# Sixteen expert blocks computed between the routing steps of the last batch

## The edit

The first 16 blocks that are certain to be full after three batches (a count rounded down by expert) come from a first table, computed on VectorE in the third quad of the last batch, while the last of the rows of batch three are scattered. The scatters of each batch are placed earlier in the following batch so that they are done in time. The 16 blocks have four buffers laid over tensors of the attention stage that are no longer used, one bank for the output, and two halves of two banks for the hidden layer. TensorE alternates: one block step, one routing step, for nine steps, and then seven block steps. The results stay in y_early; ten are scattered before the end of the stage and six at the start of the next. The second table, which leaves out the 16 blocks, is computed in four pieces between the early blocks ten to thirteen. The expert stage has 23 blocks.

```diff
+EARLY = (CHOICES * (N - T) - E * (BLK - 1)) // BLK
+EARLY_SLOTS = 4
+NBLK_LATE = NBLK - EARLY
+LATE_SCATTERS = 6
+EARLY_TABLE_AFTER = 9
...
-SCATTERS = {(2, 4): (0, 1), (2, 5): (2, 3), (2, 6): (4, 5), (2, 7): (6, 7), (2, 8): (8,), (2, 9): (9,),
-            (2, 10): (10,), (3, 4): (11,), (3, 5): (12,), (3, 6): (13,), (3, 8): (14,), (3, 9): (15,)}
+SCATTERS = {(1, 9): (0,), (1, 10): (1,), (1, 11): (2,), (2, 1): (3,), (2, 2): (4,), (2, 4): (5, 6, 7), (2, 5): (8, 9),
+            (2, 6): (10, 11), (2, 7): (12,), (2, 8): (13,), (2, 9): (14,), (2, 10): (15,)}
...
+    hp_e = [ring_max[0], ring_max[1], ring_exp[1], ring_exp[2]]
+    yp_e = ring_max[2][:, 0:BT * C]
+    tp_e = ring_exp[0][:, 0:BLK]
...
+        def load_early(i):
+
+            n = i % EARLY_SLOTS
+            row = sp.value_load(table_early[0:1, 1, i:i + 1], min_val=0, max_val=REGION * E)
+            sp.dma_start(xin_e[n], rows_dram[bass.ds(row, BLK), :].rearrange("(j p) c -> p j c", p=P))\
+              .then_inc(early_rows_in[n], 16)
+            wrow = sp.value_load(table_early[0:1, 0, i:i + 1], min_val=0, max_val=P * (E - 1))
+            sp.dma_start(up_e[n], w_all[bass.ds(wrow, P), 0:w1]).then_inc(early_w_in[n], 16)
+            sp.dma_start(down_e[n], w_all[bass.ds(wrow, P), w1:]).then_inc(early_w_in[n], 16)
+
+        def refill_early(i):
+
+            sp.wait_ge(early_y_ready, i - EARLY_SLOTS + 1)
+            load_early(i)
+
+        def pad_rows(experts_here):
+            for e in experts_here:
+                row = sp.value_load(carry_i[0:1, e:e + 1], min_val=REGION * e, max_val=REGION * e + N)
+                sp.dma_start(rows_dram[bass.ds(row, BLK), :].rearrange("(j p) c -> p j c", p=P), pad[:, :, :])\
+                  .then_inc(padded, 16)
+
+        sp.wait_ge(early_tab_done, 1)
+        for half in range(2):
+            sp.wait_ge(scattered[half], ROWS_STEP * (B - 1))
+        sp.wait_ge(exp_full, (QUADS * B - 1) * NEXP)
+        sp.wait_ge(v_ready, QUADS * B)
+        for i in range(EARLY_SLOTS):
+            load_early(i)
         store_x1(B - 1, 0)
+        refill_early(4)
         load_rows(B - 1, 0)
+        for i in range(5, 8):
+            refill_early(i)
         store_x1(B - 1, 1)
+        refill_early(8)
         load_rows(B - 1, 1)
+        for i in range(9, 13):
+            refill_early(i)
         sp.wait_ge(carry_done, 1)
-
-        for e in range(E):
-            row = sp.value_load(carry_i[0:1, e:e + 1], min_val=REGION * e, max_val=REGION * e + N)
-            sp.dma_start(rows_dram[bass.ds(row, BLK), :].rearrange("(j p) c -> p j c", p=P), pad[:, :, :])\
-              .then_inc(padded, 16)
+        pad_rows(range(0, 3))
+        refill_early(13)
+        pad_rows(range(3, 6))
+        refill_early(14)
+        pad_rows(range(6, E))
+        refill_early(15)
         sp.dma_start(rows_dram[REGION * E:REGION * E + BLK, :].rearrange("(j p) c -> p j c", p=P), pad[:, :, :])\
           .then_inc(padded, 16)
         sp.wait_ge(padded, 16 * (E + 1))
...
+        def scatter_early(i):
+
+            pool.wait_ge(early_y_ready, i + 1)
+            for j in range(BT):
+                pool.indirect_dma_start(y_dram[:, :], bass.IndirectOffsetOnAxis(ap=dest_early[:, i, j:j + 1], axis=0),
+                                        y_early[:, i, j, :], None,
+                                        bounds_check=NOWHERE - 1, oob_is_err=False).then_inc(early_written, 16)
+
+        for i in range(3):
+            scatter_early(i)
         inverse_std(B - 1, 1)
+        scatter_early(3)
         scatter(B - 1, range(JR))
+        scatter_early(4)
         scatter(B - 1, range(JR, 2 * JR))
+        for i in range(5, EARLY - LATE_SCATTERS):
+            scatter_early(i)
         for half in range(2):
             pool.wait_ge(scattered[half], ROWS_STEP * B)
...
+        take_x_early(0)
+        for i in range(EARLY):
+            if i + 1 < EARLY:
+                take_x_early(i + 1)
+            take_hidden_early(i)
+            if i and FLUSH[i - 1:i] == ["y1-"]:
                 gate_exp(B - 1, 0)
-        gate_exp(B - 1, 1)
+            if i and FLUSH[i - 1:i] == ["rl1-"]:
+                gate_exp(B - 1, 1)
+            if i < len(FLUSH):
+                side_job(FLUSH[i], flush_at(FLUSH[i]))
...
+        def early_table():
+
+
+            step = early_tab_step
+            dve.wait_ge(place_step, 3 * 2 * (B - 1))
+            dve.wait_ge(side_free, side_at(B - 1, 1, "rk1-") + 1)
+            dve.scalar_tensor_tensor(out=count[:, :], in0=carry[:, :], scalar=float(1 - BLK), in1=first_row[:, :],
+                                     op0=ALU.add, op1=ALU.subtract).then_inc(step, 1)
...
+        def finish_early(i):
+
+            n = i % EARLY_SLOTS
+            dve.wait_ge(early_rows_in[n], 16 * (i // EARLY_SLOTS + 1))
+            dve.tensor_copy(dest_early[:, i, :], xin_e[n][:, :, C + 1])
+            dve.tensor_scalar(first_e[:, :], xin_e[n][:, :, C + 1], float(N), None, ALU.is_lt).then_inc(early_first_done, 1)
+            dve.wait_ge(early_first_done, i + 1)
+            for j in range(BT):
+                ins = dve.tensor_scalar(x_first_e[:, j, :], xin_e[n][:, j, 0:C], first_e[:, j:j + 1], None, ALU.mult)
+            ins.then_inc(early_x_first_done, 1)
+            dve.wait_ge(early_yp_full, i + 1)
+            dve.tensor_tensor(y_sum_e, yp_e.rearrange("p (j c) -> p j c", c=C),
+                              down_e[n][:, HC * C + HC:].unsqueeze(1).to_broadcast([P, BT, C]), ALU.add)\
+               .then_inc(early_y_summed, 1)
+            dve.wait_ge(early_y_summed, i + 1)
+            dve.wait_ge(early_x_first_done, i + 1)
+            for j in range(BT):
+
+                ins = dve.scalar_tensor_tensor(out=y_early[:, i, j, :], in0=y_sum_e[:, j, :],
+                                               scalar=xin_e[n][:, j, C:C + 1], in1=x_first_e[:, j, :],
+                                               op0=ALU.mult, op1=ALU.add)
+            ins.then_inc(early_y_ready, 1)
...
+                if (b, q, g) == (B - 1, 2, EARLY_TABLE_AFTER):
+                    early_table()
...
+        for n, job in enumerate(FLUSH):
+            for part in range(3 if job == "y1-" else 2 if job[:2] == "rk" else 1):
+                run_side(B, 0, job, flush_at(job), part)
+            if job == "otr1-":
                 for part in range(2):
                     normalise(B - 1, 0, part)
-            for part in range(3 if job == "y1-" else 2 if job[:2] == "rk" else 1):
-                run_side(B, 0, job, flush_at(job), part)
+            if job in ("y1-", "rl1-"):
+                half = 0 if job == "y1-" else 1
+                top_two(B - 1, half)
+                for part in range(2):
+                    one_hots(B - 1, half, part)
+            finish_early(n)
             if job == "y1-":
-                top_two(B - 1, 0)
-                for part in range(2):
-                    one_hots(B - 1, 0, part)
                 for part in range(2):
                     normalise(B - 1, 1, part)
                 gates(B - 1, 0)
             if job == "rl1-":
-                top_two(B - 1, 1)
-                for part in range(2):
-                    one_hots(B - 1, 1, part)
                 gates(B - 1, 1)
-        block_tables()
+        for i in range(len(FLUSH), EARLY):
+            if i - len(FLUSH) < 4:
+                late_table(i - len(FLUSH))
+            finish_early(i)
...
+        def turn_early(i):
+
+            n = i % EARLY_SLOTS
+            pe.wait_ge(early_rows_in[n], 16 * (i // EARLY_SLOTS + 1))
+            if i == 0:
+                pe.wait_ge(max_taken, QUADS * B * NMAX)
+                pe.wait_ge(exp_done, QUADS * B * NEXP)
+            else:
+                pe.wait_ge(early_xt_done, i)
+            for j in range(BT):
+                ins = pe.transpose(tp_e[:, P * j:P * (j + 1)], xin_e[n][:, j, 0:C], ident[:, :])
+            ins.then_inc(early_turned, 1)
+
+        def up_early(i):
+            n = i % EARLY_SLOTS
+            pe.wait_ge(early_w_in[n], 32 * (i // EARLY_SLOTS + 1))
+            pe.wait_ge(early_xt_done, i + 1)
+            if i > 1:
+
+                pe.wait_ge(early_hid_done, HC * (i - 1))
+            for k in range(HC):
+                ins = pe.matmul(hp_e[2 * (i % 2) + k // 2][:, BLK * (k % 2):BLK * (k % 2 + 1)], up_e[n][:, P * k:P * (k + 1)],
+                                xt_e[i % 2], start=True, stop=True)
+                if k % 2:
+                    ins.then_inc(early_hp_full, 1)
+
+        def down_early(i):
+            pe.wait_ge(early_hid_done, HC * (i + 1))
+            if i:
+
+                pe.wait_ge(early_y_summed, i)
+            for j in range(BT):
+                for k in range(HC):
+                    ins = pe.matmul(yp_e[:, C * j:C * (j + 1)], hid_e[:, i % 2, k, P * j:P * (j + 1)],
+                                    down_e[i % EARLY_SLOTS][:, C * k:C * (k + 1)], start=k == 0, stop=k == HC - 1)
+            ins.then_inc(early_yp_full, 1)
+
```

(202 more changed lines are left out.)

## What the kernel has to compute

```python
x = _layernorm(x + attention(x))                      # 4096 tokens of 128
logits = xt @ Wr + br
top_vals, top_idx = jax.lax.top_k(logits, 2)
gate = softmax(where(mask, logits, -inf))
h = relu(einsum('td,edh->teh', xt, W1) + b1)          # 8 experts, hidden 512
y = einsum('teh,ehd->ted', h, W2) + b2
out = einsum('ted,te->td', y, gate)
x = _layernorm(x + out)
```

## The kernel as it stood

| | before |
|---|---|
| median of 3 (us) | 795.44 |
| lowest to highest (us) | 793.77 to 804.99 |
| profiled execution (us) | 794.78 |
| its span (us) | 792.9 |
| TensorE busy (us, share of span) | 679.9 (86%) |
| VectorE busy | 543.5 (69%) |
| ScalarE busy | 447.4 (56%) |
| GpSimd busy | 295.2 (37%) |
| mean granted TensorE clock | 0.909 |

### Its profile

How to read it: one execution, slowest core, us unless ns; L and a number is a source line. 1 busy time by engine, 2 the same in 40 slices (tenths; PEclk the granted TensorE clock), 3 DMA queues, 4 the chain that set the end, 5 groups by cost and what they waited for, 6 DMA issues and landing times. The chain is left out here.

```text
span 792.9 us, 16375 instructions
## 1 busy us (share of the span) xinstructions
PE 679.9 (86%) x5614; PEld 435.1 (55%) x5614; DVE 543.5 (69%) x1462; ACT 447.4 (56%) x942; POOL 295.2 (37%) x391
## 2 busy tenths in 40 slices
PE   3899999799999999999989999999512999999920
PEld 2565555455545555554555554543311999999920
DVE  5888888589998888998878899840440344444435
ACT  3017677466676776667767667687200555555506
POOL 6011242212223644124553221373261345545555
PEclk8559999799999999999999999999755999999975
DMA  3415215404302542330551430010144987787234
GB/s 101 79 30 85 63 20 70 76 3 65 121 5 39 103 65 43 70 94 6 82 104 28 72 95 1 4 40 14 43 138 124 321 234 232 221 227 225 74 141 181
DMA packets 53897, 74.12 MB, mean 93 GB/s; under 512 B 8109, under 2 KB 38575, under 8 KB 53824
## 3 DMA queue, kind: packets, MB, share of 16 engines
q1 hardware_dynamic: 47456, 61.56, 32.3%
q0 software_dynamic: 4544, 8.47, 3.4%
q10 hardware_dynamic: 1824, 3.15, 1.2%
HBM read 41.78 MB, written 14.76 MB: 71 GB/s over the span
## 5 line engine op out<-in xcount | busy, mean ns | idle before, releaser
L656 ACT ACTIVATE pt<-ring_exp 128x512 f32<-128x512 f32 (+2 forms) x640 | 318.9, 558 | 198.4 <-PE ring_exp L1074 194.8
L742 DVE TENSOR_REDUCE neg<-ring_max 128x1 f32<-128x512 f32 (+3 forms) x640 | 369.9, 629 | 54.6 <-PE ring_max L1058 37.8
L1053 PE MATMUL ring_max<-k_st,q_st 62*128 62x512 f32 (+3 forms) x768 | 268.6, 434 | 13.7 <-DMA k_st<-qk 8.3
L1074 PE MATMUL ring_exp<-q_st,k_st 64*128 64x512 f32 (+3 forms) x768 | 243.8, 412 | 7.7 <-DMA q_st<-shift_t 5.5
L1053 PEld LDWEIGHTS ring_max<-k_st,q_st 62*128 62x128 f32 x768 | 134.6, 197 | 98.8 <-DVE neg L742 81.2
L1090 PE MATMUL o_bank<-pt,v_aug 128*32 128x512 f32 (+3 forms) x1536 | 166.6, 506 | 10.2 <-issue 9.1
L1074 PEld LDWEIGHTS ring_exp<-q_st,k_st 64*128 64x128 f32 x768 | 127.6, 189 | 70.6 <-ACT pt L656 44.6
L551 POOL TENSOR_SCALAR_AFFINE_SELECT pt<-pt 128x512 f32<-128x512 f32 x128 | 81.4, 637 | 190.3 <-ACT pt L656 185.2
L1058 PE MATMUL ring_max<-mask_r,mask_l 64*128 64x64 bf16 x1024 | 111.9, 202 | 0.0
L1332 POOL DMA_INDIRECT y_dram<-y_gated,dest_i x78 | 76.7, 983 | 81.4 <-DVE y_gated L1424 69.5
L1370 ACT ACTIVATE hid<-hp,w 128x256 f32<-128x256 f32 x156 | 65.4, 470 | 22.4 <-PE hp L1484 21.4
(11 more groups left out here) (134 smaller groups left out, 461.3 us busy)
## 6 DMA issues: line engine op xcount, KB each, us to landing
w<-in_w_all SPq DMA_DIRECT2D x39, 578.0 KB, 4.5
xin<-rows_dram SPq DMA_DIRECT2D x39, 130.0 KB, 3.0
rows<-x_dram SPq DMA_DIRECT2D x16, 256.0 KB, 3.8
q_st<-high SPq DMA_DIRECT2D x60, 64.0 KB
k_st<-high SPq DMA_DIRECT2D x60, 64.0 KB
q_st<-qk SPq DMA_DIRECT2D x60, 64.0 KB
k_st<-qk SPq DMA_DIRECT2D x60, 64.0 KB
x_res<-in_x SPq DMA_DIRECT2D x4, 512.0 KB, 4.1
```

What stands on the lines that cost most here:

```text
L656: act.activation(pt[:, slot, head_slice(heads), 0:w], ring_exp[(FILL0[g] + k) % RING_EXP][:, 0:len(heads) * w] .rearrange("p (h w) -> p h ...
L742: dve.tensor_reduce(neg[:, q % 2, piece, head_slice(heads), i], ring_max[n % RING_MAX][:, 0:len(heads) * w].rearrange("p (h w) -> p h w", ...
L1053: last = pe.matmul(out, q_st[rows, q, h // 2, P * i:P * (i + 1)], k_st[rows, q, h // 2, k0:k0 + w], start=True, stop=not diag)
L1074: last = pe.matmul(ring_exp[s % RING_EXP][:, place * w:(place + 1) * w], k_st[rows, q, h // 2, P * j:P * (j + 1)], q_st[rows, q, h // 2, q ...
```

## Timing with the edit

Faster: a run takes 3.3% less time than it did.

The changed kernel takes 771.24 us (median of 5, 768.03 to 781.4) against 795.44 us before (median of 5, 793.77 to 808.99). The ratio is 0.967, with a 95% interval of 0.9624 to 0.9716: faster by about 24 us.

A forecast was written before the change was run, and what follows sets the result against it. TensorE was taken to bound the expert stage: 59.7 us saved there, less a 33 us later start, is 26.7 us, less 1.5 us for the first table and moved scatters, 25 us gained: 770 us, between 761 and 782 us.

The forecast's parts named there:

- Blocks taken out: Expert stage: 16 of 39 blocks leave it at 3.73 us each, 59.7 us saved.
- Nine blocks with a routing step each: Routing stretch of the last batch: TensorE alternates block and routing step, 4.5 us a block for the first nine.
- Seven blocks more: After the nine: 4.1 us a block, loads queued on SyncE behind nine pad transfers; all sixteen about 69 us.
- From the last scatter to the first up-projection: Start of the expert stage: 13.8 us before, about 12 us without the landing of a scatter.
- The first table and the moved scatters: Within the batches, ahead of the last routing: a cost of 1.5 us.
- The sum: 59.7 us saved less a 33 us later expert stage: 26.7 us gained, less 1.5 us elsewhere: 25 us.
- The way to the other side: Early blocks wait, clock falls, 6.5 us a block: stage starts 69 us later, kernel about 806 us; no separate chance given.

The follow-up runs named there:

- the first profile: The changed kernel, unaltered, profiled with its measured runs: a slower execution of 779.9 us, ratio 0.967, against 769.51 us in the second profiling.

## Afterwards

### Why the prediction was right, with two terms that were off and partly cancelled

**The cause of the gain, 24 us of 795.44 (ratio 0.967).** Sixteen expert blocks of 3.73 us each leave a stage that TensorE bounds, and run where TensorE had been waiting for the routing of the last batch. From the first up-projection to the end the kernel got 59.8 us shorter (181.6 to 121.8 us), and the stretch ahead of it only 37.1 us longer (51.6 to 88.7 us). That it is the filling of the routing's gaps is shown by the kernel that runs the same sixteen blocks, with the same tables and scatters, after the nine routing steps: it keeps only a ratio of 0.992. In the part that the change touches, from the end of attention to the end of the span, it gains 3.7 us instead of 22.7; of the 19.0 us lost, 17.9 lie ahead of the first up-projection. Nine routing steps alone hold TensorE up for 23.2 us; between blocks they cost 5.6 us.

**Blocks taken out: 16 x 3.73 = 59.7 us saved.** Right: 58.4 and 59.8 us in two profiles.

**Nine blocks with a routing step each, 4.5 us a block.** Right: 4.51 and 4.60 us.

**Seven blocks more, 4.1 us a block, with their loads queued on SyncE behind nine pads (stores of empty rows).** Mis-sized: 5.09 us, 35.6 us instead of 28.7, so 7 us too little. Three pads issued ahead of the load of a block take 3.07 us, TensorE then waits 4.24 us for the rows, and the clock falls behind that wait: 3.62 us for an up-projection of 1.89. With the pads issued after the last load of a block and nothing else changed, the seven took 29.8 us (4.26 us each), the stretch from the end of attention to the first up-projection 82.0 us instead of 88.7, and the kernel 768.5 us at a ratio of 0.9599 (0.954 to 0.9659, against 0.9624 to 0.9716 with the pads between).

**From the last scatter to the first up-projection, 12 us without the landing of the scatter.** Mis-sized the other way: from the last result of an early block to that up-projection it was 7.9 us (647.02 to 654.93 us in the first profile). The landing had been taken as 2 us of the 13.8 us that this stretch took before; but GpSimd's first instruction of the next stage came 7.12 us after its last scatter. In the changed kernel that time passes while TensorE still computes, and the next stage begins 0.29 us after the last result of a block.

**The first table and the moved scatters, 1.5 us.** Not seen, and not excluded: the scatters moved alone gave a ratio of 0.9996 (0.9957 to 1.0034), and in one profile of the changed kernel the attention stage ended at 557.30 us, ahead of the 559.74 us of the kernel before. The interval is wider than 1.5 us, and the table was not run by itself.

**The sum.** The expert stage was to start 33 us later behind the end of attention and starts 37.1 us later. So the 26.7 us forecast for the touched part stand against 22.7 us, and the 25 us forecast for the whole kernel against 24.2 us between the medians. The 770 us met 771.24 because an error of 7 us and one of 4 us had opposite signs, and because an allowance of 1.5 us elsewhere did not show; it was not because each step held.

**The way to the other side, blocks that wait until the clock is gone and take 6.5 us.** It did not come, but part of it did: one wait of this kind, 4.24 us behind the pads. The mean over the sixteen steps was 77.0 / 16 = 4.81 us, and the clock was 1.00 through the nine interleaved ones.

### What to carry to other kernels

When a chain of short dependent steps leaves the bounding engine idle, independent work put between the steps pays by the idle time that it fills: count that time, with the queue's drain and the stage boundary behind the chain, and expect little past it. Here, with no pads between the loads, nine blocks gained 15.5 us in the touched part, twelve 25.0 us and sixteen 29.4 us, by one profile each. And read the issuing queue beside the buffers before fewer blocks are tried: transfers that nobody waits for yet, put ahead of one that the bounding engine needs, cost 3.07 us of issue, 4.24 us of waiting and a fall of the clock, and with them sixteen blocks looked worse than twelve (22.7 us).

### What was not expected of the hardware

- TensorE's granted clock was at its lower level (0.50, which is 1.2 GHz) from 540 to 550 us in one profile of the changed kernel, with TensorE busy for 9.48 of the 10 us; in another profile of the same kernel it was at the upper level (1.00, 2.4 GHz) from 540 to 556 us, busy for 15.57 of 16 us. The attention stage ended 9.3 us later in the first. The kernel before with only its scatters moved, which has no early loads, showed 0.68 in the same stretch, at a DMA share of 0.00, so the loads are not needed for it; what brings it about stays open. The page "TensorE: Matmul & The Clock Gate" of the Trainium skill says in "What's actually happening" that the throttled state is the default and that activity releases it. In this stretch it did not, and the measurement decides.
- After the last indirect scatter of GpSimd in the first stage, its first instruction of the next stage came 7.12 us later in the kernel before, 8.58 us with nine early blocks, 6.52 us with twelve, and 7.17 us with sixteen and the pads last. The page "DMA: Bandwidth & Descriptors" of the Trainium skill gives, in "Anatomy of one DMA — SWDGE (gpsimd) path", about 2.0 us for one such transfer plus its bytes. Before, the last scatter of the expert stage took 2.12 us in the chain that ended last, near that figure, so a single transfer's time does not account for the 7 us. Nor does the boundary between the stages: in the changed kernel, where the last scatter had ended 12.3 us before, the next stage began 0.29 us after the last result. What makes up the rest stays open.
